# A pre-norm decoder layer with top-2 experts: projections unrolled, split attention rows in two buffers, one chunk of scatters left to the experts

## The edit

`load_weights` is gone. `project` loads the matrices itself, turns and splits the first in four quarters before the first chunk of tokens, and the others between the products of the first chunk. Its loops over iterations become straight code, and semaphores count without credit. In `finish` the split attention has two buffers, and its splitting comes earlier in the order of ScalarE and VectorE; the staging of weights has one buffer in place of two, and `bias` shares the room of `g_rows`. `LATE` goes from 2 to 1.

```diff
-LATE = 2
+LATE = 1
-def load_weights(nc, name, weights, hi, lo, ident, first_loads):
-    ...
 def project(nc, name, src, chunks, norm, weights, outs, ident, neg_half, split=None):
+    LAST = BATCH * chunks
+    turning = 0 if split else len(weights)
-        def passes(eng, chunk):
-            with eng.Fori(0, BATCH - 1) as it:
-                for u in range(chunks):
-                    chunk(it, u, True)
-            for u in range(chunks):
-                chunk(BATCH - 1, u, False)
+        def turn_at(u, n):
+            if u == 0 and turning:
+                return ("matrix", n // KT + 1, n % KT) if n < KT * (turning - 1) else ("tokens", 1, n - KT * (turning - 1))
+            if n % (NOUT // TPC) == 0 and u + 1 < LAST:
+                return "tokens", u + 1, n // (NOUT // TPC)
+            return None
...
         @block.sync
+            if turning:
+                load_matrix(0)
+            load(0)
+            for m in range(1, turning):
+                load_matrix(m)
+            load(1)
+            for u in range(LAST):
...
         @block.vector
+            def matrix_low(m, k):
+                dve.wait_ge(hi_ready, matrix_at(m) + k + 1)
+                part = w_lo[:, m, k].rearrange("p (q n) -> p q n", n=P)
+                nc.vector.tensor_tensor(part, turned[k % 2][:, :, :], w_hi[:, m, k].rearrange("p (q n) -> p q n", n=P).bitcast(F32),
+                                        ALU.subtract).then_inc(lo_ready, 1)
...
             if norm:
-                variance(0, 0)
-                normalise(0, 0)
+                variance(0)
+            for k in range(KT if turning else 0):
+                matrix_low(0, k)
+            if norm:
+                normalise(0)
             for t in range(TPC):
-                split_lo(0, 0, t)
+                tokens_low(0, t)
             if norm:
-                variance(0, 1)
-                normalise(0, 1)
-            passes(dve, chunk)
+                variance(1)
+                normalise(1)
+            for u in range(LAST):
                 for n in range(NOUT):
+                    turn = turn_at(u, n)
+                    if turn and turn[0] == "matrix":
+                        matrix_low(*turn[1:])
+                    elif turn:
+                        tokens_low(*turn[1:])
...
         @block.tensor
+            def turn_matrix(m, k):
+                if k == 0:
+                    pe.wait_ge(raw_loaded[m], 16)
+                after(pe, lo_ready, matrix_at(m) + k - 1)
+                for q in range(KT):
+                    mm = nc.tensor.transpose(turned[k % 2][:, q, :], raw[:, m, q, k * P:(k + 1) * P], ident[:, :])
+                mm.then_inc(turned_ready, 1)
...
 def finish(nc, name, attn_t, out_w, out_b, residual, gate_w, ...):
-        a_hi = sb("a_hi", [P, KT, CH], F32R)
-        a_lo = sb("a_lo", [P, KT, CH], F32R)
+        a_hi = sb("a_hi", [P, 2, KT, CH], F32R)
+        a_lo = sb("a_lo", [P, 2, KT, CH], F32R)
-        raw = sb("raw", [P, 2, KT, D])
+        raw = sb("raw", [P, KT, D])
+        bias = g_rows[0:1]
...
             def load_weight(m):
-                if m == 1:
-                    sp.wait_ge(ow_lo_ready, 1)
-                after(sp, w_lo_ready, m - 1)
+                sp.wait_ge(ow_lo_ready, 1)
+                after(sp, w_lo_ready, m)
...
-                if c % 2 == 0 and c // 2 + 1 < EXPERTS:
+                if c % 2 and c // 2 + 1 < EXPERTS:
                     load_weight(c // 2 + 1)
...
             def attention_high(c):
                 act.wait_ge(a_loaded[c % 2], 16 * (c // 2 + 1))
-                after(act, acc_ready, TPC * c)
+                after(act, acc_ready, TPC * (c - 1))
...
             for c in range(CHUNKS):
+                if c + 3 < CHUNKS:
+                    attention_high(c + 3)
                 after(act, scored, c)
...
                     weight_high(c // 2)
-                if c + 3 < CHUNKS:
-                    attention_high(c + 3)
...
             def gate(c):
...
                 dve.sem_inc(masked, 1)
-                if c + 3 < CHUNKS:
-                    attention_low(c + 3)
...
             dve.wait_ge(made, 16)
+            attention_low(1)
             for t in range(TPC):
                 add_projection(0, t)
-            attention_low(1)
...
                     if t == 0 and c + 1 < CHUNKS:
                         variance(c + 1)
+                    if t == 1 and c + 3 < CHUNKS:
+                        attention_low(c + 3)
```

More of the change, by code:

```diff
@@ L137, in project @@
 def project(nc, name, src, chunks, norm, weights, outs, ident, neg_half, split=None):
     NOUT = 4 * len(weights)
+    LAST = BATCH * chunks
+    turning = 0 if split else len(weights)
     with ExitStack() as ctx:
         sb = lambda n, shape, dt=F32: ctx.enter_context(nc.sbuf_tensor(f"{name}_{n}", shape, dt))
-        sig = lambda n, per, credit=0, step=1: Signal(nc, ctx, f"{name}_{n}", per, credit, step)
+        sem = lambda n: nc.alloc_semaphore(f"{name}_{n}")
         w_hi, w_lo = split or (sb("w_hi", [P, len(weights), KT, D], F32R), sb("w_lo", [P, len(weights), KT, D], F32R))
+        raw = sb("raw", [P, max(1, turning), KT, D if turning else 1])
@@ L148, in project @@
         x_in = sb("x_in", [P, 2, TPC, D])
[L149 to L160, removed]
@@ L172, in project @@
         acc = [ctx.enter_context(nc.psum_tensor(f"{name}_acc{n}", [P, D], F32)) for n in range(4)]
[L174 to L181, removed]
+        src_v = src.rearrange("(c t p) d -> c p t d", p=P, t=TPC)
@@ L182, in project @@
         NSPLIT = 4 * sum(o[0] == "T" for o in outs)
-        out_hi_ready = sig("out_hi_ready", NSPLIT * chunks)
-        out_lo_ready = sig("out_lo_ready", NOUT * chunks, 4)
         dmas = lambda n: 2 if n < NSPLIT else 1
         stores = [sum(dmas(n) for n in range(s, NOUT, 4)) for s in range(4)]
-        stored = [sig(f"stored{s}", stores[s] * chunks, 4, step=16) for s in range(4)]
-        block = ctx.enter_context(nc.Block())
-        TURN = {t * NOUT // TPC: t for t in range(TPC)}
-        def passes(eng, chunk):
-            with eng.Fori(0, BATCH - 1) as it:
-                for u in range(chunks):
-                    chunk(it, u, True)
-            for u in range(chunks):
-                chunk(BATCH - 1, u, False)
+        raw_loaded = [sem(f"raw_loaded{m}") for m in range(turning)]
@@ new lines, in project, with after @@
+        loaded = [sem(f"loaded{u}") for u in range(2)]
+        step = sem("dve_step")
+        rooted = sem("rooted")
+        normed = sem("normed")
+        turned_ready = sem("turned_ready")
+        hi_ready = sem("hi_ready")
+        lo_ready = sem("lo_ready")
+        acc_ready = sem("acc_ready")
+        out_hi_ready = sem("out_hi_ready")
+        out_lo_ready = sem("out_lo_ready")
+        stored = [sem(f"stored{s}") for s in range(4)]
+        block = ctx.enter_context(nc.Block())
+        def after(eng, semaphore, value):
+            if value > 0:
+                eng.wait_ge(semaphore, value)
@@ new lines, in matrix_at, with chunk_at @@
+        def matrix_at(m):
+            return 0 if m == 0 else TPC + KT * m
+        def chunk_at(u):
+            return TPC if turning and u == 0 else KT * turning + TPC * u
+        def turn_at(u, n):
[4 more added lines that the diff above has]
+            return None
@@ L206, in _, with load @@
         def _(sp):
-            def load(it, u):
+            def load(u):
                 if norm:
[L210 to L215, removed]
+                    after(sp, normed, TPC * (u - 1))
+                elif u >= 2:
+                    sp.wait_ge(turned_ready, chunk_at(u - 2) + TPC)
+                sp.dma_start(x_in[:, u % 2], src_v[u]).then_inc(loaded[u % 2], 16)
@@ L216, in chunk, with load_matrix @@
+            def load_matrix(m):
+                sp.dma_start(raw[:, m], weights[m][0].rearrange("(k p) n -> p k n", p=P)).then_inc(raw_loaded[m], 16)
+            if turning:
[5 more added lines that the diff above has]
+            for u in range(LAST):
                 for n in range(NOUT):
                     kind, g, s = outs[n // 4][0], n % 4, n % 4
-                    if n == 0 and (more or u + 2 < chunks):
-                        load(it, u + 2)
@@ L220, in chunk @@
-                    sp.wait_ge(out_lo_ready.sem, out_lo_ready.at(it, u * NOUT + n + 1))
+                    if n == 0 and u + 2 < LAST:
+                        load(u + 2)
+                    sp.wait_ge(out_lo_ready, u * NOUT + n + 1)
                     if kind == "T":
-                        tok = slice(u * CH, (u + 1) * CH)
-                        sp.dma_start(outs[n // 4][1][it * HG + g, :, tok], out_hi[:, s].bitcast(F32)).then_inc(stored[s].sem, 16)
-                        sp.dma_start(outs[n // 4][2][it * HG + g, :, tok], out_lo[:, s].bitcast(F32)).then_inc(stored[s].sem, 16)
-                    else:
-                        t0 = u * CH + g * P
```

(205 more changed lines are left out.)

9 lines of the change are left out of this document (1 added, 8 removed).

## What the kernel has to compute

```python
x = x + attn(layernorm(x), causal)                      # q, k, v = x @ W.T, output @ W_o.T
x = x + xattn(layernorm(x), ctx)                        # q from x, k and v from ctx (x @ W), output @ W_o + b_o
xf = layernorm(x)
topk_scores, topk_idx = lax.top_k(xf @ gate_W + gate_b, 2)     # 4 experts
weights = softmax(topk_scores)
expert = lambda: layernorm(relu(layernorm(xf @ W1 + b1, g1, be1)) @ W2 + b2, g2, be2)
x = x + sum(weights * chosen experts' outputs) + xf
```

## Baseline

| | |
|---|---|
| median of 3 runs | 4392.72 us (4384.69 to 4401.05) |
| profiled execution: time, span | 4395.31 us, 4393.6 us |
| TensorE busy | 4007.7 us, 91% of the span |
| VectorE, ScalarE, GpSimd busy | 2715.0, 2119.2, 2592.9 us |
| first projection: low part of the first chunk's tokens done | 44.75 us |
| `finish`: first load issued | 3563.33 us |
| `experts`: first instruction, first scatter, lists asked for, first product | 3827.53, 3828.40, 3882.70, 3894.78 us |

### Its profile

How to read it: one execution, slowest core, us unless ns; L and a number is a source line. 1 busy time by engine, 2 the same in 40 slices (tenths; PEclk the granted TensorE clock), 3 DMA queues, 4 the chain that set the end, 5 groups by cost and what they waited for, 6 DMA issues and landing times. The chain is left out here.

```text
span 4393.6 us, 60336 instructions
## 1 busy us (share of the span) xinstructions
PE 4007.7 (91%) x21522; PEld 2473.6 (56%) x21522; DVE 2715.0 (62%) x4942; ACT 2119.2 (48%) x3905; POOL 2592.9 (59%) x964
## 2 busy tenths in 40 slices
PE   6997999997989998999999999999999967459997
PEld 5884555554767886444444444444444435348885
DVE  4435777773543335777777777777777525337675
ACT  2112555554332110566666666666666634336665
POOL 0002455454000001799999999999999945548887
PEclk8996999998999997999999999999999978679998
DMA  4546544522545556022222222222222036644444
GB/s 144 181 158 143 115 95 101 115 51 92 189 172 167 174 177 169 17 59 59 59 57 59 59 59 59 59 59 59 59 59 59 6 139 125 126 82 78 84 81 63
DMA packets 270843, 424.34 MB, mean 97 GB/s; under 512 B 31562, under 2 KB 131914, under 8 KB 264395
## 3 DMA queue, kind: packets, MB, share of 16 engines
q1 hardware_dynamic: 246826, 381.84, 33.7%
q0 software_dynamic: 19776, 36.85, 5.0%
q10 hardware_dynamic: 3968, 2.10, 0.2%
HBM read 250.18 MB, written 170.52 MB: 96 GB/s over the span
## 5 line engine op out<-in xcount | busy, mean ns | idle before, releaser
L884 DVE TENSOR_REDUCE cross_neg_max<-cross_scores 128x1 f32<-128x512 f32 x2048 | 1265.7, 677 | 394.8 <-PE cross_scores L711 394.8
L668 POOL TENSOR_TENSOR cross_partial<-cross_partial,cross_probs 128x2048 f32<-128x2048 f32 x320 | 1465.6, 4580 | 67.3 <-ACT cross_probs L835 29.0
L835 ACT ACTIVATE cross_probs<-cross_shifted 128x512 f32<-128x512 f32 x2048 | 1074.4, 607 | 741.4 <-PE cross_shifted L723 706.5
L711 PE MATMUL cross_scores<-cross_k_stack,cross_q_stack 96*128 96x512 f32 x2048 | 876.8, 438 | 40.2 <-DVE cross_neg_max L884 27.2
L723 PE MATMUL cross_shifted<-cross_q_stack,cross_k_stack 98*128 98x512 f32 x2048 | 851.9, 420 | 11.6 <-ACT cross_probs L835 5.6
L723 PEld LDWEIGHTS cross_shifted<-cross_q_stack,cross_k_stack 98*128 98x128 f32 x2048 | 387.9, 190 | 382.6 <-issue 232.0
L711 PEld LDWEIGHTS cross_scores<-cross_k_stack,cross_q_stack 96*128 96x128 f32 x2048 | 395.8, 193 | 287.5 <-DVE cross_neg_max L884 224.1
L835 ACT ACTIVATE self_probs<-self_shifted 128x512 f32<-128x512 f32 (+3 forms) x768 | 358.5, 491 | 351.6 <-PE self_shifted L726 268.0
L884 DVE TENSOR_REDUCE self_neg_max<-self_scores 128x1 f32<-128x512 f32 (+3 forms) x768 | 388.4, 548 | 189.4 <-PE self_scores L711 97.0
L739 PE MATMUL cross_out<-cross_probs,cross_v 128*32 128x512 f32 x4096 | 492.7, 598 | 0.0
L711 PE MATMUL self_scores<-self_k_stack,self_q_stack 96*128 96x512 f32 (+3 forms) x768 | 308.4, 423 | 22.4 <-DMA self_k_stack<-k_hi 10.0
(11 more groups left out here) (273 smaller groups left out, 6101.3 us busy)
## 6 DMA issues: line engine op xcount, KB each, us to landing
cross_k_stack<-k_hi SPq DMA_DIRECT2D x30, 1024.0 KB, 19.3
kv_x_in<-in_ctx SPq DMA_DIRECT2D x16, 1024.0 KB, 5.5
k_hi<-kv_out_hi SPq DMA_DIRECT2D x64, 256.0 KB, 2.6
k_lo<-kv_out_lo SPq DMA_DIRECT2D x64, 256.0 KB, 3.3
v<-kv_out_n SPq DMA_DIRECT2D x64, 256.0 KB, 2.3
cross_v<-v SPq DMA_DIRECT2D x32, 512.0 KB, 25.8
self_q_stack<-q_hi SPq DMA_DIRECT2D x30, 512.0 KB, 6.9
self_k_stack<-k_hi SPq DMA_DIRECT2D x30, 512.0 KB, 15.2
```

Source lines behind the costliest of these rows:

```text
L668: nc.gpsimd.tensor_tensor(total, total, own, ALU.add).then_inc(pool_added.sem, 1)
L711: mm = nc.tensor.matmul(scores[at][:, 0:width], q_st[0:96, w, h, q0:q0 + P], k_st[0:96, w, h, half * WIDE:half * WIDE + width], start=True ...
L835: nc.scalar.activation(probs[:, e % NE % PB, h, f:], shifted[n % SHIFTED][:, f:], ACT.Exp).then_inc(exped.sem, 1)
L884: nc.vector.tensor_reduce(neg_max[:, q % 2, column(a), half:half + 1], scores[n % (SLOTS * ROUNDS) % AHEAD][:, 0:width], AX.X, ALU.max, ne ...
```

## A guess before measuring

The long attention stages, bound by TensorE, stay unchanged; GpSimd and the DMA pace the stage behind the cross attention once scatters begin. Terms -16 - 5 - 7 + 20 - 12 = -20 us gave 4372 us, range 4340 to 4398.

## Measured

New time over old: 0.9979, so close to no change.

The changed kernel takes 4387.05 us (median of 19 runs, 4376.99 to 4391.60) against 4395.10 for the kernel before: ratio 0.9979, 95% interval 0.9973 to 0.9985, about 9 us. Forecast were 20. The nineteen times follow the mean granted clock of TensorE: the five runs at 0.952 of full speed took 4376.99 to 4383.82 us, the eight at 0.948 or 0.949 took 4387.56 to 4391.60, so runs of one kernel differ by more than the change is worth.

A forecast was written before the change was run, and what follows sets the result against it.

The forecast's parts named there:

- First matrix ahead, the others between products: Opening of the kernel: first product starts near 29 us, 21 us earlier; eight further turnings between products cost 5; net -16 us.
- Straight code drops six loop edges: Two projections: straight code drops six loop edges; allowed -5 us, with no profile row read on them.
- The second buffer gains 7 us in the first chunks: Stage behind the cross attention: a second buffer removes TensorE's 4.22 us wait until the scatters begin; -7 us.
- Sixteen scatters more at the end of the stage: Stage behind the cross attention: the extra sixteen scatters stand last, +20 us; experts lose as many, -12 us after SyncE's queue.
- The way to a slower kernel: ScalarE asks for attention three chunks ahead behind a delayed load; 10 us of waiting in five chunks, about 4420 us.
- Nothing later: Stage behind the cross attention: after the first chunks GpSimd and DMA set the pace, about 27 us a chunk; no further gain.

## Looking back

### Why the prediction was too large

The main cause: of the three parts of the change only the projections gain. With the new projections alone the kernel took 4373.20 us, against 4390.74 for the kernel before (ratio 0.9958, 18 us less) and 4380.98 for the whole change, all measured together. The rest of the change therefore costs 7.8 us. The second buffer for the split attention gives nothing measurable: with the old projections and one chunk of scatters left to the experts, the kernel took 4410.21 us with the new order and buffers and 4413.03 with the old (ratios 1.0011 and 1.0010). Leaving one chunk of scatters to the experts instead of two costs: 4 us on the kernel before (ratio 1.0010, 1.0000 to 1.0021), and some 10 by the changed kernel's 0.9979 against 0.9956 with two chunks left, which were not measured beside each other. Its sign is clear from the 7.8 us and the waits below, its size only loosely known. So of the forecast 20 us, the 12 for straight code and for the second buffer did not come.

Each point starts with a step of the forecast and what it was counted at.

- *First matrix ahead, the others between products: 21 us earlier, 5 us of turnings, net 16.* The mechanism held, and the size was small. The first product starts 24.1 us earlier (26.31 instead of 50.43 us): the tokens landed by 11.99 us, 2 us sooner than the estimate, the way from the statistics to the last low part took 13.5 us, about as forecast (10.9 + 2.8), and the 5.7 us that lay between that part and the first product before shrank to 0.8. The first scores of the self attention come 21.1 us earlier, so the turnings took back 3 us, not 5. In the runs the new projections are worth 18 us alone, and 14 by putting the old ones back into the changed kernel.
- *Straight code drops six loop edges: 5 us.* This step failed. It rested on no row, and the trace of the kernel before had one to read. Across an edge TensorE goes on without a pause; here a product group, the turning that opens the new iteration and the next group:

```profile
120.95 1.08 PE L379 MATMUL qkv_acc<-qkv_w_hi,qkv_xt_lo 128*128 128x512 f32 x4
121.87 0.60 PE L359 MATMUL qkv_turned<-ident,qkv_x_n 128*128 128x128 f32 x4
122.22 1.21 PE L376 MATMUL qkv_acc<-qkv_xt_hi,qkv_w_hi 128*128 128x512 f32 x4
```

  The projection of the context, where only the loops change, takes 396.6 us from its first product to the first scores of the cross attention before and 397.4 after; over all profiles it is 396.4 to 396.9 with loops and 397.4 to 397.7 without. So the term measured nothing there.
- *The second buffer gains 7 us in the first chunks, kept to the end.* This step failed too: the gain of the first chunks was larger (14.0 us at the third norm), and in the runs nothing of it is left (4410.21 us with, 4413.03 without, as above). In the profiled execution it was gone at the fifth chunk. Once the scatters run, a store of 1 MB releases the next load only 21.6 to 27.6 us after its issue, SyncE is held by it, and the loads behind it come late for ScalarE (24.4 us of waits in three chunks). Another execution of the same kernel kept 10.8 us to the last norm. Over all profiles the last norm starts 219.4 to 233.0 us into the stage with the new order and 221.6 to 233.2 with the old, so executions differ by more than the buffer gives. "Nothing later" should have been "and given back".
- *Sixteen scatters more at the end of the stage: +20; the experts' lists come 12 us earlier.* Sign and place were right. With the changed kernel, VectorE's wait at the end of the stage went from 1.27 us with two chunks left to the experts to 22.51 with one, and the opening of the experts from 67.3 to 52.0 us: +21 and -15 in these traces. All profiles agree: a wait of 1.27 to 5.96 us and an opening of 65.0 to 67.3 with two chunks left, 21.88 to 23.98 and 50.2 to 53.2 with one. In the runs the net cost is 4 to 10 us, by the two comparisons above, against the forecast 8.
- *The way to a slower kernel, ScalarE held by late attention rows for 50 us.* The wait came true in kind, at half the size, and only ate the early gain. With the load issued a chunk sooner these waits went away and VectorE waited 20 us for residual rows instead; whether that kernel is faster was not settled (ratio 0.9945, 0.9924 to 0.9966, with runs in two groups, and 285.5 us for the stage in its trace against 287.6 and 280.2 in two traces of the changed kernel).

With the two failed steps set to nothing the forecast's own sum reads -16 + 8 = -8. That this lies so near the measured -9 is in part luck: the first term measured 14 to 18 us in the runs and the second 4 to 10.

### What to carry to other kernels

Before moving work from the opening of one stage to the end of another, look at what runs beside it in either place: here the scatters stood beside loads that had to be waited for anyhow, and were moved to where little was left to hide them. A lead in the first chunks of a pipeline is worth what is left of it at the last one, and a stage whose length differs by 7 us between two executions of one kernel is to be judged by runs, not by one trace of each. An allowance without a row, like that for the loop edges, is to be read from the trace or set to zero.

### What the runs showed of the hardware

Plain stores land late while small scatters run, far later than the bytes of the scatters suggest. In the kernel before, the store of the first chunk (issued at 3605.42) released the next load 4.26 us later; that of the third, with the same store ahead of it but after the first scatters (3656.42), took 20.69. One scatter moves 128 entries of 8 bytes. In each of the eight profiles the delay begins with the first scatter: stores issued before it release the next load 4.2 to 10.6 us later, stores issued after it 13.1 to 35.0. That the scatters are the cause is read from this moment; no run leaves them out. SyncE before:

```profile
3605.42 0.38 SPq L1374 DMA_DIRECT2D out<-finish_x_in  x1
3609.68 0.36 SPq L1349 DMA_DIRECT2D finish_x_in<-x  x1
...
3661.99 0.38 SPq L1374 DMA_DIRECT2D out<-finish_x_in  x1
3682.68 0.36 SPq L1349 DMA_DIRECT2D finish_x_in<-x  x1
```

The Trainium skill, "DMA: Bandwidth & Descriptors", section "SWDGE vs HWDGE vs iDMA", has DMAs issued by software on GpSimd and those of the hardware queues feed different internal queues of the same engines, which take turns between them. The stores agree with that; no run here tells the sharing of engines from the cost of many small writes.

GpSimd is free 0.96 us after it issues a scatter, but behind the last one of the stage it waited another 14.61 us in the changed kernel before the next stage opened. And the second of two loads of sets of columns, whose elements lie 4 bytes at a time, held SyncE for 16.85 us, while the first, of the same shape, held it for 0.74; in the eight profiles they took 16.09 to 19.44 and 0.50 to 2.76.
